# Setup merged into a loop-free projection stage, and a bias table stored reversed

### What is the reference?

```
x = x + causal_attention(layernorm(x))      # q, k, v = xn @ W.T + b; 16 heads of 8; scores + bias[rel. position]; out @ Wo.T + bo
x = x + tree_ffn_attention(layernorm(x))    # three trees of 16 leaves (hard routing) give q, k, v; softmax(q k) v
x = x + attention16(layernorm(x))           # q, k, v = xn @ W; softmax over all keys, then the causal mask
x = x + time_mix_ffn(layernorm(x))          # sigmoid(xr @ W_r) * (relu(xk @ W_k)^2 @ W_v)
```

### What does the change do?

- The stages setup and proj1 become one stage, "open". Each chunk of x has its own load and semaphore. The last loads (`w1`, `w2`, `b1`, `b2`, `mu`) move to the route stage, where POOL also splits the first tree's weights and the second biases (before: ACT in route, DVE in setup).
- The projection is written out for all 8 chunks, in both layers, with no hardware loop. ACT applies the normalisation (before: DVE). The high part comes straight from PSUM by an activation, with no f32 copy of q and k; the rest comes from PSUM on DVE (before: POOL from SBUF); the low part is made by POOL (before: DVE). Each is done for q and k apart. There are three part buffers instead of two.
- The one-hot table is reversed, so `ebias` comes from DRAM in one load and is not flipped. POOL reads it with step -1 in heads1.

```diff
+    def refine(self, dve, c):
+        u = c % 2
+        r, t = self.inv[:, u, :], self.half[:, u, :]
+        if c >= 2:
+            dve.wait_ge(self.xn_ready, c - 1)
+        dve.wait_ge(self.root_ready, c + 1)
+        dve.reciprocal(r, self.root[:, u, :]).then_inc(self.inverted, 1)
+        dve.wait_ge(self.inverted, c + 1)
+        dve.scalar_tensor_tensor(t, r, -0.5, r, ALU.mult, ALU.mult).then_inc(self.halved, 1)
+        dve.wait_ge(self.halved, c + 1)
+        dve.tensor_tensor(t, t, self.var[:, u, :], ALU.mult).then_inc(self.scaled, 1)
+        dve.wait_ge(self.scaled, c + 1)
+        dve.scalar_tensor_tensor(r, t, 1.5, r, ALU.add, ALU.mult).then_inc(self.inv_ready, 1)
+        dve.wait_ge(self.inv_ready, c + 1)
+        dve.scalar_tensor_tensor(self.shift[:, u, :], self.mv[:, u, :, 0], -1.0, r, ALU.mult, ALU.mult).then_inc(self.shift_ready, 1)
+    def apply(self, act, c):
+        u = c % 2
+        act.wait_ge(self.shift_ready, c + 1)
+        if c >= 2:
+            act.wait_ge(self.xn_turned, c - 1)
+        for t in range(TPC):
+            last = act.activation(self.xn[:, u, t, :], self.x[:, c * TPC + t, :], ACT.Identity,
+                                  bias=self.shift[:, u, t:t + 1], scale=self.inv[:, u, t:t + 1])
+        last.then_inc(self.xn_ready, 1)
...
+def project_heads(nc, m, g, w, ins=None):
+    first = ins is not None
...
+            def opening():
+                load_x(0)
+                sp.dma_start(rel[:, :], ins["L0_attn_rel_emb"]).then_inc(rel_loaded, 16)
+                sp.dma_start(onehot[:, :], ins["bucket_onehot"]).then_inc(rel_loaded, 16)
+                for i in range(4):
+                    sp.dma_start(wnat[:, i, :], ins[squares[i]]).then_inc(heads_loaded, 16)
+                load_x(1)
+                for i in range(4, 7):
+                    sp.dma_start(wnat[:, i, :], ins[squares[i]]).then_inc(rest_loaded, 16)
+                for f, n in enumerate("qkv"):
+                    sp.dma_start(nodes_nat[f * NODES:(f + 1) * NODES, :], ins[f"L0_ffn_{n}_node_w"]).then_inc(rest_loaded, 16)
+                for c in range(2, NCH):
+                    load_x(c)
...
+                sp.wait_ge(erow_ready, 2)
+                sp.dma_start(g["erow_dram"], erow[:, :]).then_inc(erow_stored, 16)
+                sp.wait_ge(made, 10)
+                for half in (0, HALF):
+                    sp.dma_start(g["masks"][HALF - half:P - half, 1, :, :], g["masks"][half:half + HALF, 0, :, :]).then_inc(masks_swapped, 16)
+                sp.wait_ge(erow_stored, 16)
+                sp.dma_start(g["ebias"][:, :, :], bass.AP(g["erow_dram"].tensor, 1, [[1, P], [ERW, HEADS], [1, NEAR]])).then_inc(eb_loaded, 16)
+                sp.dma_start(g["bo"][:, :], everyone("L0_attn_bo")).then_inc(later_loaded, 16)
+                for f, nm in enumerate("qkv"):
+                    sp.dma_start(g["node_b"][:, f * NODES:(f + 1) * NODES], everyone(f"L0_ffn_{nm}_node_b")).then_inc(later_loaded, 16)
+                for i, name in enumerate(["L1_attn_Wq", "L1_attn_Wk", "L1_attn_Wv"]):
+                    sp.dma_start(g["w_c"][:, i, :], ins[name]).then_inc(later_loaded, 16)
...
+            for k in range(NCH + 1):
+                if k >= 1:
+                    store(k - 1, 1, mid_ready)
+                if k < NCH:
+                    store(k, 0, hi_ready)
+                if k >= 1:
+                    store(k - 1, 2, lo_ready)
...
+            def rests(c):
+                for i in range(2):
+                    dve.wait_ge(hi_ready, 2 * c + i + 1)
+                    if c >= 2:
+                        dve.wait_ge(lo_ready, 2 * (c - 2) + i + 1)
+                    if first:
+                        ins_ = dve.scalar_tensor_tensor(rest[:, c % 2, i, :], psQK[c % 2][:, i, :], g["bias_qk"][:, i:i + 1],
+                                                        parts[c % BUFS][:, i, 0, :], ALU.add, ALU.subtract)
                     else:
-                        last = dve.tensor_copy(vout, vin)
-                last.then_inc(v_taken, 1)
-
-            def lows(c, u, early):
-
-                dve.wait_ge(mid_ready, c + 1)
-                dve.tensor_tensor(parts[u][:, :, 2, :], rest[:, u], parts[u][:, :, 1, :], ALU.subtract).then_inc(lo_ready, 1)
-
-            pipeline(dve, [(scale, 1), (statistics, 0), (values, 3), (lows, 4)])
+                        ins_ = dve.scalar_tensor_tensor(rest[:, c % 2, i, :], psQK[c % 2][:, i, :], HEAD_SCALE if i == 0 else 1.0,
+                                                        parts[c % BUFS][:, i, 0, :], ALU.mult, ALU.subtract)
+                    ins_.then_inc(rest_ready, 1)
+            def values(c):
+                dve.wait_ge(v_done, c + 1)
+                v_all = g["v_all"][:, :, :, :].rearrange("p h (c t) e -> p c t h e", t=TPC)[:, c]
+                vin = psV[c % 2][:, :].rearrange("p (t h e) -> p t h e", t=TPC, h=HEADS)
+                if first:
+                    bv = g["bv"][:, :]
+                    bv = bass.AP(bv.tensor, bv.offset, [list(bv.ap[0]), [0, TPC], [HD, HEADS], [1, HD]])
+                    dve.tensor_tensor(v_all, vin, bv, ALU.add).then_inc(v_taken, 1)
+                else:
+                    dve.tensor_copy(v_all, vin).then_inc(v_taken, 1)
...
+            for k in range(NCH + 2):
+                if k < NCH:
+                    norm.refine(dve, k)
+                if k == 0 and first:
+                    dve.wait_ge(heads_turned, 1)
+                    dve.tensor_copy(g["w_a"][:, :, :], psQK[1][:, 0, :].rearrange("p (i d) -> p i d", d=D)).then_inc(heads_copied, 1)
+                if k + 1 < NCH:
+                    statistics(k + 1)
+                if k >= 2:
+                    rests(k - 2)
+                    values(k - 2)
...
+            for c in range(NCH):
+                for i in range(2):
+                    pool.wait_ge(mid_ready, 2 * c + i + 1)
+                    p = parts[c % BUFS]
+                    pool.tensor_tensor(p[:, i, 2, :], rest[:, c % 2, i, :], p[:, i, 1, :], ALU.subtract).then_inc(lo_ready, 1)
...
+            def high(c, i):
+                act.wait_ge(qk_done, 2 * c + i + 1)
+                if c >= BUFS and i == 0:
+                    act.wait_ge(stored[c % BUFS], 16 * STORES * (c // BUFS))
+                out, src = parts[c % BUFS][:, i, 0, :], psQK[c % 2][:, i, :]
+                if first:
+                    act.activation(out, src, ACT.Identity, bias=g["bias_qk"][:, i:i + 1]).then_inc(hi_ready, 1)
+                else:
+                    act.activation(out, src, ACT.Copy, scale=HEAD_SCALE if i == 0 else 1.0).then_inc(hi_ready, 1)
+            def middle(c, i):
+                act.wait_ge(rest_ready, 2 * c + i + 1)
+                act.activation(parts[c % BUFS][:, i, 1, :], rest[:, c % 2, i, :], ACT.Copy).then_inc(mid_ready, 1)
...
+            norm.take_root(act, 0)
+            for k in range(NCH + 2):
+                if k < NCH:
+                    norm.apply(act, k)
+                if k + 1 < NCH:
+                    norm.take_root(act, k + 1)
+                if k >= 2:
+                    middle(k - 2, 0)
+                if k < NCH:
+                    turned(k)
+                if k == 0 and first:
+                    act.wait_ge(rest_turned, 1)
+                    act.activation(g["w_d"][:, :, :], psQK[1][:, 1, 0:3 * D].rearrange("p (i d) -> p i d", d=D), ACT.Copy).then_inc(rest_copied, 1)
+                    act.activation(g["node_wT"][:, :], psQK[1][:, 1, 3 * D:3 * D + FF * NODES], ACT.Copy).then_inc(rest_copied, 1)
+                    act.wait_ge(bias_loaded, 48)
+                if 1 <= k <= NCH:
+                    high(k - 1, 0)
+                if k >= 2:
+                    middle(k - 2, 1)
+                if 1 <= k <= NCH:
+                    high(k - 1, 1)
...
+            for c in range(NCH):
+                if c + 1 < NCH:
+                    turn(c + 1)
+                project(c)
...
@@ -660,7 +697,9 @@
                 for kb, unit in zip(NEAR_ORDER, NEAR_AFTER):
                     pool.wait_ge(slot_taken, ring.index(n, unit) + 1)
                     a, w = place(kb, kb), near_width(kb)
-                    pool.tensor_tensor(pr[:, a:a + w], pr[:, a:a + w], g["ebias"][:, n // B, 0:w], ALU.mult).then_inc(near_done, 1)
+                    eb = g["ebias"][:, n // B, :]
+                    pool.tensor_tensor(pr[:, a:a + w], pr[:, a:a + w], bass.AP(eb.tensor, eb.offset + NEAR - 1, [list(eb.ap[0]), [-1, w]]),
+                                       ALU.mult).then_inc(near_done, 1)
...
+            def split_weights():
+                pool.wait_ge(w_loaded[0], 32)
+                for k in range(2):
+                    hi, lo = g["wp"][k]
+                    pool.tensor_copy(hi[:, :], first_weights(k)).then_inc(w_hi, 1)
+                    pool.wait_ge(w_hi, k + 1)
+                    pool.tensor_tensor(lo[:, :], first_weights(k), hi[:, :].bitcast(F32), ALU.subtract)
+            def split_second_bias():
```

(145 more changed lines are left out.)

294 lines of the change are left out of this document (83 added, 211 removed).

### What did one profiled run look like?

How to read it: one execution, slowest core, us unless ns; L and a number is a source line. 1 busy time by engine, 2 the same in 40 slices (tenths; PEclk the granted TensorE clock), 3 DMA queues, 4 the chain that set the end, 5 groups by cost and what they waited for, 6 DMA issues and landing times. The chain is left out here.

```text
span 1973.2 us, 48626 instructions
## 1 busy us (share of the span) xinstructions
PE 1671.8 (85%) x19042; PEld 1065.8 (54%) x19066; DVE 1583.8 (80%) x2620; ACT 1240.4 (63%) x2385; POOL 756.6 (38%) x1503
## 2 busy tenths in 40 slices
PE   2529999999955599999999852999999999999935
PEld 1316667676735487877676630444444444444524
DVE  1759999999929699998655566999999999999455
ACT  1427888888841244544433341888899888888825
POOL 0117888888864201000000021444444444444324
PEclk9758999999975599999999875899999999999958
DMA  7352222222222366657100053111111111111031
GB/s 171 112 176 71 85 85 87 85 86 86 80 69 46 38 96 91 95 92 85 25 1 0 1 176 120 47 55 55 55 56 56 56 56 56 56 56 56 16 98 43
DMA packets 131173, 141.86 MB, mean 72 GB/s; under 512 B 22733, under 2 KB 103818, under 8 KB 130954
## 3 DMA queue, kind: packets, MB, share of 16 engines
q1 hardware_dynamic: 117034, 135.50, 27.5%
q10 hardware_dynamic: 13920, 3.36, 1.0%
HBM read 92.70 MB, written 44.98 MB: 70 GB/s over the span
## 5 line engine op out<-in xcount | busy, mean ns | idle before, releaser
L895 DVE TENSOR_REDUCE heads_mx<-heads_psM 128x1 f32<-128x1024 f32 x512 | 602.2, 1220 | 37.7 <-PE heads_psM L984 21.6
L964 ACT ACTIVATE heads_probs<-heads_psS 128x512 f32<-128x512 f32 x1024 | 546.0, 601 | 76.9 <-PE heads_psS L1007 70.8
L663 POOL TENSOR_TENSOR heads_probs<-heads_probs,one_ebias 128x256 f32<-128x256 f32 (+1 forms) x512 | 341.6, 692 | 82.2 <-ACT heads_probs L694 81.9
L933 POOL TENSOR_TENSOR heads_masked<-heads_probs,g_tri 128x128 f32<-128x128 f32 x512 | 233.7, 456 | 359.8 <-ACT heads_probs L964 359.6
L627 DVE TENSOR_REDUCE heads_mx<-heads_psM 128x1 f32<-128x1024 f32 (+7 forms) x512 | 349.7, 750 | 11.0 <-PE heads_psM L705 10.5
L694 ACT ACTIVATE heads_probs<-heads_psS 128x512 f32<-128x512 f32 x576 | 316.4, 603 | 65.9 <-PE heads_psS L705 60.7
L984 PE MATMUL heads_psM<-heads_kS,heads_qS 48*128 48x512 bf16 x1024 | 230.1, 394 | 36.7 <-DMA heads_kS<-k_parts 27.9
L1007 PE MATMUL heads_psS<-heads_qS,heads_kS 50*128 50x512 bf16 x1024 | 237.8, 388 | 0.7 <-ACT heads_probs L964 0.3
L1446 ACT ACTIVATE trees_hid_hi<-trees_hid 128x512 fp32r<-128x512 f32 x192 | 121.6, 634 | 154.0 <-DVE trees_hid L1467 153.2
L727 PE MATMUL heads_psM<-heads_kS,heads_qS 48*128 48x512 bf16 (+3 forms) x768 | 148.0, 336 | 30.2 <-DMA heads_kS<-k_parts 27.4
L1467 DVE SCALAR_TENSOR_TENSOR trees_hid<-trees_psH,g_b,trees_chosen 128x512 f32<-128x512 f32 x192 | 143.9, 750 | 33.5 <-DMA trees_chosen<-leaf_choice 15.8
(11 more groups left out here) (238 smaller groups left out, 3180.2 us busy)
## 6 DMA issues: line engine op xcount, KB each, us to landing
heads_qS<-q_parts SPq DMA_DIRECT2D x256, 96.0 KB
heads_kS<-k_parts SPq DMA_DIRECT2D x256, 96.0 KB
trees_chosen<-leaf_choice SPq DMA_DIRECT2D x96, 256.0 KB
head_outputs<-heads_oT SPq DMA_DIRECT2D x128, 128.0 KB
q_parts<-proj_parts SPq DMA_DIRECT2D x16, 384.0 KB, 2.6
k_parts<-proj_parts SPq DMA_DIRECT2D x16, 384.0 KB, 3.3
q_parts<-proj_parts SPq DMA_DIRECT2D x16, 256.0 KB, 3.5
k_parts<-proj_parts SPq DMA_DIRECT2D x16, 256.0 KB, 3.6
```

The source lines that it names most:

```text
L663: pool.tensor_tensor(pr[:, a:a + w], pr[:, a:a + w], g["ebias"][:, n // B, 0:w], ALU.mult).then_inc(near_done, 1)
L895: dve.tensor_reduce(mx[:, n % 2, k:k + 1], psM[k % 2][:, :], AXX, ALU.max, negate=True).then_inc(max_taken, 1)
L933: pool.tensor_tensor(masked[n % 2][:, kb, :], probs[n % 2][:, kb, kb * P:(kb + 1) * P], g["tri"][:, 0:P], ALU.mult).then_inc(near_done, 1)
L964: act.activation(probs[n % 2][:, kb, h * CH:(h + 1) * CH], ring.bank(i)[:, :], ACT.Exp).then_inc(slot_taken, 1)
```

### How fast was the old version?

| what | us |
|---|---|
| median of 3 runs (lowest, highest) | 1973.1 (1972.66, 1973.49) |
| the profiled execution: time, and its span | 1974.91, 1973.2 |
| busy in the span: PE, DVE, ACT, POOL | 1671.8, 1583.8, 1240.4, 756.6 |
| setup: weights turned by PE from | 7.9 |
| setup: last copies of `ebias` by ACT, from first to last start | 39.0 to 47.2 |
| first statistics of proj1; first instruction of DVE in heads1 | 48.7; 132.1 |
| last store issued by proj1, by proj3 | 128.4, 1198.1 |
| granted TensorE clock, 60 to 80, 80 to 100, 100 to 120 us | 0.76, 0.80, 0.71 |

### What was expected?

The start was taken as bound by an order of work, not an engine. Setup 43 us plus 18 us in each of two projections made 79 us off, less 3 us for splitting: 76 off, 1897 us, range 1876 to 1922.

### Did it help?

Run time went down by 4.5%.

The changed kernel takes 1883.9 us (median of 4 runs, 1882.6 to 1885.5), the kernel before 1972.9 us (4 runs, 1971.6 to 1973.5). The ratio is 0.955, 95% interval 0.9534 to 0.9567. The profiled execution of the changed kernel has a span of 1880.8 us, against 1973.2 us.

What follows compares the result with a forecast made beforehand.

Steps and rivals of the forecast that it cites:

- The setup leaves the path: Start of the program: first chunk's statistics no longer wait for the whole setup stage (48.7 us); 43 us leave the path.
- A projection of 65 us: Both layers' projections, first statistics to next stage: from 83.4 us to about 65, so 18 us off in each.
- 6.5 us per chunk plus filling: Projection: each chunk falls from 9.3 us to 6.5, plus two more chunks of filling, which are shorter.
- a low clock: Projection: PE's clock taken near 0.75, giving PE 5.0 to 6.5 us per chunk.
- crossings between engines: Projection: counted on top of the engines' work (ACT 4.3, DVE 4.8, PE 5.0 to 6.5) to reach 6.5 us per chunk.
- Filling and draining: Projection: two more chunks of filling, shorter ones, counted beside the 6.5 us chunks in the 65 us.
- named waits: Old projection loop: POOL's subtraction follows 7.13 us idle waiting for ACT; ACT waits 3.49 us for two buffers' stores.
- Splitting on GpSimd hides in its idle time: Route stage: weight and bias splitting, at most 18 us, falls into POOL's 47.0 us idle; 3 us counted as cost.
- The bias table read backwards: Rival, first head stage: POOL's multiplications cost half as much again, 175 us, 61 hidden, kernel near 2011 us; slower 0.05.

### Why was the prediction right, and where its sizes were off?

VectorE is DVE in the profile, ScalarE ACT, TensorE PE and GpSimd POOL.

**The main cause of the outcome.** The kernel is 89 us faster for two causes that can be had apart. With the projection of both layers rewritten and nothing merged the kernel took 1918.5 us, so the rewrite is worth 54 us; the merged setup is worth the other 35 us. With the rewrite a chunk of 512 tokens takes 5.0 us instead of 9.3, mainly because waits are gone: between 79 and 98 us of the kernel before, VectorE, the busiest engine, was busy 12.4 us of 19, which is about 6 us of the 9.3 in a chunk. Two parts of the rewrite were put back one at a time in the changed kernel: two part buffers in place of three cost 38 us, and the low parts (the third of the bf16 parts of q and k) on VectorE in place of GpSimd cost 23 us, some of it through TensorE's clock, which was granted at 0.88 there and not at 1.00. The first makes the stores release the engines, the second makes VectorE wait for ScalarE and ScalarE for VectorE. They overlap, so they are not to be added. What the halves of 512, the missing f32 copies and the normalisation on ScalarE give by themselves was not run.

**The setup leaves the path: right.** It was said that the statistics and the first products stand behind the whole setup, and 43 us would go. The first statistics came 44.7 us earlier.

**A projection of 65 us: right in direction, mis-sized.** This is the step that missed most. It was reckoned as 6.5 us per chunk plus filling, 18 us off in each layer; measured were 61.3 us in the first and 55.8 us in the second, 22 and 27 us off. A chunk takes 5.0 us. The estimate took a low clock and added crossings between engines, as if the chunk's chain were still serial. The work of two engines was about right (ScalarE was given 4.3 us, and its rows show 4.54 us busy in 5.0; VectorE was given 4.8 and shows 4.83, in part by luck, as some of it is four element instructions of 0.16 us that last up to 0.7 us beside GpSimd), but the crossings cost ScalarE only 0.20 and 0.27 us. TensorE was given 5.0 to 6.5 us at a clock near 0.75; the granted clock stood at 1.00 in the middle of the projection, and TensorE needs 3.2 us of the 5.0. Over eight chunks 1.5 us each make 12 us. Filling and draining were put at 13 us and took 21.3 us in the first layer and 15.8 us in the second, so they gave 8 and 3 us of that back. Two things behind this are in the rows: the first normalisation of layer one starts 5.9 us after its statistics, and when the last arithmetic of that stage is done, at 56.5 us, the stores still hold the next stage back until 65.3 us. That the stores would set the end was not in the prediction.

**Why the old chunk took 9.3 us.** The prediction named waits, but not the ring they form. VectorE's low part waited for ScalarE's last instruction of the iteration; VectorE's next normalisation stood behind that low part; TensorE's turn and ScalarE's next instructions stood behind the normalisation. Moving ScalarE's middle parts to the front of its iteration, in the old kernel, cut a chunk from 9.2 to 7.2 us, with the same instructions. Part of that is not the order: VectorE's low part, 2.40 us while it stood beside a GpSimd subtraction, took 1.23 us once the two no longer met. The move gained only 11 us in total; the rows show waits of 2.33 us for GpSimd's subtraction and 1.00 us for the two buffers next, but neither was taken away in a run of the old kernel. The hardware loop, in contrast, cost nothing: with it unrolled and nothing else the kernel took 1973.0 us, ratio 1.0007 (0.9997 to 1.0016).

**Splitting on GpSimd hides in its idle time: wrong.** It was said that GpSimd idles 47.0 us in the route stage, and 3 us were put down. The stage grew by 8.9 us, from 97.0 to 105.9, and with the splitting left out it took 97.0 again. GpSimd's idle time was there, and the splitting took 12.3 us, less than the 18 us allowed for. But VectorE, 92 to 95% busy from 521 to 601 us, sets that stage's length, and VectorE's short instructions were held while GpSimd ran: 2.31 us instead of 0.16, beside a GpSimd subtraction of 2.38 us. VectorE's 370 instructions of the stage took 82.3 us with the splitting and 73.8 us without it. In the kernel before, two of the same subtractions stood at the stage's start, where VectorE mostly waits, and the stage took 97.0 us. The Trainium skill, page "SBUF — State Buffer", section "Who interferes with whom", says that a VectorE instruction with two inputs in SBUF contends with a GpSimd instruction that reads SBUF, that the port pair they share is an exclusive lock, and that the order of issue decides who blocks. The trace agrees: the VectorE instruction of two SBUF inputs that started 0.10 us after the GpSimd one took 2.31 us against its 2.38 us, and they ended within 0.03 us of each other. The step that failed was to look at the idle time of the engine that receives the work and not at whom it holds up.

**The bias table read backwards: a rival that did not come.** It was priced at 175 us if it cost half as much again. A multiplication of GpSimd takes 0.695 us instead of 0.692.

**What is not explained by the change.** The first head stage was 7.3 us shorter in the profile of the changed kernel, and no part of the prediction said so. It is most likely no effect of the change: over eight profiles it took 436.0 to 443.3 us, with 436.0, 442.0, 441.5 and 440.7 us where the table is read backwards, and 443.3, 438.3, 439.7 and 439.4 us where it is read forwards. The means of the two are 440.1 and 440.2 us. It makes up about 7 of the 92 us between the two profiles.

The predicted 1897 us was 13 us above the measured 1884. Between the two profiles the sum was to be 76 us and was 92: the setup gave 2 us more than reckoned, the projections 4 and 9 us more, the head stage 7 us that were not in the sum, and the route stage took 6 us back. The medians differ by 89 us, 3 us less than the spans.

### What carries over to other kernels?

In a pipeline of engines that each work in program order, follow one iteration's waits until they close. If the last instruction of one engine's iteration releases another's, and that one's next work feeds the first, they take turns, and the period is the sum of both; moving an instruction, or giving the dependent one to a third engine, opens it. Then look at once for the second limit, here the number of buffers that the stores hold, since opening the ring alone gave 11 us of 54, and for the third, here the transfers themselves. And before work is moved to an idle GpSimd, look at whether a busy VectorE has short instructions in the same stretch; a stretch in which VectorE waits anyway is the better place.

### What did the runs show of the hardware that was not expected?

- A short VectorE instruction can be held until a long GpSimd instruction beside it ends: 2.31 us for 8 elements, which take 0.16 us. In the old projection the same made a subtraction of 1.23 us take 2.40 us beside GpSimd's of 2.12 us, and with the order changed it took a four element `tensor_scalar` instead, 1.69 us. VectorE's 512 wide subtraction of the new projection, which reads one input from PSUM, was not held: 0.75 us inside a GpSimd stretch of 3.38 us, 0.73 us with none beside it.
- In the rewritten projection the 16 DMA engines are 93 to 100% busy at 318 to 334 GB/s, with stores of 1 KB rows. Each chunk stores 1.5 MiB, so 5.0 us per chunk is near what they move.
- The granted TensorE clock was 1.00, its level of 2.4 GHz, from 20 to 50 us of the changed kernel, and four products of 512 columns took 1.88 us. From 60 to 120 us of the kernel before the mean was 0.71 to 0.80, and four of them took 1.88 us in some chunks and 3.04 to 3.62 us in others.
- A head stage of 440 us, with the same code, differed by up to 6.0 us between profiles of single executions.
